# Moving the output product to the head of the next step, and reordering four engines' queues, in a gated cross-attention block

**Profile.** How to read it: one execution, slowest core, us unless ns; L and a number is a source line. 1 busy time by engine, 2 the same in 40 slices (tenths; PEclk the granted TensorE clock), 3 DMA queues, 4 the chain that set the end, 5 groups by cost and what they waited for, 6 DMA issues and landing times.

```text
span 1655.7 us, 31460 instructions
## 1 busy us (share of the span) xinstructions
PE 1305.4 (79%) x9594; PEld 992.8 (60%) x9640; DVE 1077.5 (65%) x2203; ACT 1047.9 (63%) x1742; POOL 653.1 (39%) x724
## 2 busy tenths in 40 slices
PE   4787877887778788787788787878735888899998
PEld 3666666666656666665566666667522444466665
DVE  3765565666555666665556566655525999788887
ACT  4665666666666666665666666665525666577776
POOL 5334333333343333333433333333218876133332
PEclk9998899889988988999889889998857999999999
DMA  3222223222322232223222322232113332144444
GB/s 96 77 76 78 71 78 92 71 75 79 85 77 70 77 93 70 75 81 84 77 70 78 92 70 75 82 90 84 56 54 113 115 102 88 41 138 152 152 152 153
DMA packets 155145, 146.60 MB, mean 89 GB/s; under 512 B 41952, under 2 KB 142560, under 8 KB 155104
## 3 DMA queue, kind: packets, MB, share of 16 engines
q1 hardware_dynamic: 155104, 146.08, 29.9%
HBM read 78.39 MB, written 34.60 MB: 68 GB/s over the span
## 4 chain that ended last, share of the span: by engine, by line
issue 33%; PE 24%; POOL 15%; DMA 9%; SPq 8%; DVE 8%; ACT 2%; POOLq 1%; DVEq 0%; ACTq 0%
PE psum L912 9%; DMA r_rows<-r_dram 6%; PE psum L941 6%; SPq L325 4%; POOL o_f L472 4%; DVE acc_max L1139 4%; PE psum L725 3%; POOL o_lo L476 3%; PE psum L727 2%; PE psum L726 2%; POOL xres L442 2%; DMA x_dram<-xres 2%; POOL xn L460 2%; DVE rden_c L1041 1%; POOL ln_rs L452 1%
## 5 line engine op out<-in xcount | busy, mean ns | idle before, releaser
L1027 DVE TENSOR_REDUCE m_neg<-psum 128x4 f32<-128x480 f32 x512 | 324.3, 654 | 100.7 <-PE psum L805 93.1
L598 ACT ACTIVATE probs<-psum 120x512 f32<-120x512 f32 x512 | 290.2, 592 | 22.1 <-PE psum L835 10.6
L834 PE MATMUL psum<-q_pair,kh_hi 128*120 128x256 f32 x1024 | 282.0, 297 | 3.2 <-DVE x_max L1045 1.3
L725 PE MATMUL psum<-w_hi,o_hi 128*128 128x256 f32 x256 | 97.0, 379 | 234.7 <-POOL o_lo L476 234.5
L912 PE MATMUL psum<-xqT,w1q 128*128 (+1 forms) x978 | 249.1, 383 | 26.6 <-DVE acc_max L1139 18.4
L835 PE MATMUL psum<-q_max,kh_lo 80*120 80x256 f32 x1024 | 269.5, 284 | 0.0
L472 POOL TENSOR_TENSOR o_f<-od,r_rows 128x512 f32<-128x512 f32 x64 | 81.2, 1269 | 389.6 <-DMA r_rows<-r_dram 282.6
L834 PEld LDWEIGHTS psum<-q_pair,kh_hi 128*120 128x120 f32 x1024 | 188.2, 184 | 61.2 <-ACT probs L598 42.0
L725 PEld LDWEIGHTS psum<-w_hi,o_hi 128*128 128x128 f32 x256 | 66.1, 258 | 249.3 <-issue 188.4
L713 ACT ACTIVATE h_i<-psum,hid_bias,hid_scale 128x512 int16<-128x512 f32 x256 | 178.4, 779 | 55.3 <-PE psum L912 45.4
L805 PE MATMUL psum<-kh_hi,q_pair 128*128 128x480 f32 x512 | 203.5, 398 | 12.4 <-DVE m_neg L1027 12.3
(11 more groups left out here) (149 smaller groups left out, 2876.3 us busy)
## 6 DMA issues: line engine op xcount, KB each, us to landing
x_t<-x_dram SPq DMA_DIRECT2D x64, 512.0 KB, 4.2
x_t<-in_x SPq DMA_DIRECT2D x64, 256.0 KB, 4.3
r_rows<-r_dram SPq DMA_DIRECT2D x128, 128.0 KB
x_dram<-xres SPq DMA_DIRECT2D x64, 256.0 KB, 5.0
out<-y_t SPq DMA_DIRECT2D x32, 512.0 KB, 3.2
kh_hi<-k_hi_n SPq DMA_DIRECT2D x256, 60.0 KB, 2.8
od<-od SPq DMA_DIRECT2D x64, 128.0 KB, 2.0
ctx_t<-in_ctx SPq DMA_DIRECT2D x32, 240.0 KB, 5.4
```

The source lines that it names most:

```text
L598: act.activation(probs[0:KEYS, c, hl:hl + 2], bank[B_ST[p % 2]][0:KEYS].rearrange("k (e s) -> k e s", e=2), ACT.Exp, scale=SCALE).then_inc ...
L725: pe.matmul(dst, left[0], right[0], start=first, stop=False)
L834: pe.matmul(dst, kh_hi[:, r // 2, h, j, r % 2, c], q_pair[:, r, c, h], start=True, stop=False)
L1027: dve.tensor_reduce(m_neg[:, par, t, h:h + 4], bank[B_S[u % 2]][:, 0:HH * KEYS].rearrange("p (h k) -> p h k", h=HH), AX.X, ALU.max, negate ...
```

**Old kernel.**

| | us |
|---|---|
| median of 3 runs (lowest, highest) | 1658.78 (1658.43, 1663.2) |
| the profiled execution's own time | 1657.5 |
| its span | 1655.7 |
| TensorE busy, matmuls (share) | 1305.4 (79%) |
| VectorE busy | 1077.5 (65%) |
| ScalarE busy | 1047.9 (63%) |
| GpSimd busy | 653.1 (39%) |
| TensorE's mean granted clock | 0.902 of full |

**Task.**

```python
# x (64, 256, 256), ctx (64, 120, 256), 16 heads of 16
q = split_heads(layernorm(x) @ Wq + bq)
k = split_heads(ctx @ Wk + bk)
v = split_heads(ctx @ Wv + bv)
P = softmax(q @ k.T / 4)
O = merge_heads(P @ v)
x = x + tanh(g_xattn) * (O @ Wo + bo)
x = x + tanh(g_ffn) * quantized_ffn(layernorm(x))      # 256 -> 1024 -> 256
```

**Patch.** The output product of batch i-4 now stands in step i behind queries, transposed maxima and value projection, where that of batch i-3 stood at the end of the step before; it uses bank 0 in place of bank 4. The transposed maxima go behind the next queries, and ScalarE's max_rows to the head of its step. On VectorE the reciprocal of the denominators stands ahead of the wait for the output product. On the DMA queue the spread of the reciprocals is issued ahead of the key transfers, and the denominators ahead of the store. Keys, inputs, the second normalised half, and the low parts of queries, inputs and keys are placed in other rounds.

```diff
--- before.py
+++ after.py
@@ -176,7 +176,7 @@
         psum = keep.enter_context(nc.psum_tensor("psum", [P, 8, 512], F32))
         bank = [psum[:, i, :] for i in range(8)]
         B_XT, B_K, B_Q, B_V, B_MT = 0, 0, 1, 6, 7
-        B_S, B_ST, B_O, B_OP = (2, 3), (4, 5), (6, 7), 4
+        B_S, B_ST, B_O, B_OP = (2, 3), (4, 5), (6, 7), 0
 
 
         w_loaded = [sem(f"w_loaded{i}") for i in range(4)]
@@ -306,11 +306,8 @@
             load_column(b1_c, b1, ffn_bias_loaded)
             load_column(b2_c, b2, ffn_bias_loaded)
 
-            def keys_high_spread(pair, par, b):
-                if isinstance(pair, int):
-                    sp.wait_ge(k_hi, pair + 1)
-                if later(b, 3):
-                    sp.wait_ge(st_done_p, b * PAIRS - 2 * PAIRS)
+            def keys_high_spread(pair, par):
+                sp.wait_ge(k_hi, pair + 1)
                 for j in range(HH):
                     for g in range(2):
                         sp.dma_start(kh_hi[g * HALF + DK * j:g * HALF + DK * (j + 1), par, :, j].bitcast(F32).rearrange("x h b c k -> x h (b c k)"),
@@ -350,22 +347,22 @@
                 if exists(i, -3):
                     reciprocals_saved(i - 3, other)
                     odd_heads_moved(other, halved(r, turn, -3))
+                if exists(i, -3):
+                    reciprocals_spread(i - 3, other, halved(r, turn, -3))
                 if exists(i, 0):
                     keys_low_spread(i, halved(r, turn, 0), r // 2, par, par)
-                if exists(i, -3):
-                    reciprocals_spread(i - 3, other, halved(r, turn, -3))
                 if exists(i, 1) and r % 2 == 1:
-                    keys_high_spread(halved(r, turn, 1), ((r + 1) // 2) % 2, i + 1)
+                    keys_high_spread(halved(r, turn, 1), ((r + 1) // 2) % 2)
                 if exists(i, -1) and exists(i, 3):
                     sp.wait_ge(xres_ready, i)
                     load_x(i + 3, slot(r, 3))
                 if r % 2 == 0 and exists(i, 4):
                     sp.wait_ge(ct_lo, halved(r, turn, 2) + 1)
                     load_ctx(i + 4)
+                if exists(i, -2):
+                    denominators(i - 2, par)
                 if exists(i, -4):
                     store(i - 4, r)
-                if exists(i, -2):
-                    denominators(i - 2, par)
                 if isinstance(i, int) and i == 2:
                     sp.wait_ge(wlo, 4)
                     sp.dma_start(w1_raw, w1.rearrange("(c p) d -> p c d", p=P)).then_inc(w1_loaded, 16)
@@ -631,26 +628,28 @@
 
             def step(i, r, turn):
                 par, other = r % 2, 1 - r % 2
+                if exists(i, -1):
+                    max_rows(i - 1, other)
                 if exists(i, 1):
                     queries_high(i + 1, slot(r, 1))
                 for p in range(PAIRS):
                     if exists(i, -1):
                         exp_pair(i - 1, p)
+                    if p == 1 and exists(i, 2):
+                        second_normalised(i + 2, par, slot(r, 2))
                     if p == 1 and exists(i, -2):
                         heads_kept(i - 2, par, 1, od_second)
                     if p == 3 and exists(i, 2):
-                        second_normalised(i + 2, par, slot(r, 2))
-                    if p == 3 and exists(i, 2) and r % 2 == 0:
-                        keys_high(halved(r, turn, 2), r // 2, turn)
+                        inputs_high(i + 2)
                     if p == 3 and exists(i, 0):
                         for h in range(2):
                             queries_high_again(i, r, par, h)
                     if p == 5 and exists(i, -3):
                         o_high(i - 3)
-                    if p == 5 and exists(i, 2):
-                        inputs_high(i + 2)
                     if p == 6 and exists(i, -1):
                         heads_kept(i - 1, other, 0, od_first)
+                if exists(i, 2) and r % 2 == 0:
+                    keys_high(halved(r, turn, 2), r // 2, turn)
                 if r % 2 == 1 and exists(i, 3):
                     context_high(halved(r, turn, 3), ((r + 3) // 2) % 2)
                 if isinstance(i, int) and i == -1:
@@ -659,21 +658,19 @@
                     act.activation(w_raw[:, 3], w_raw[:, 3], ACT.Copy, scale=tanh_x[:]).then_inc(gwo, 1)
                     act.wait_ge(gwo, 1)
                     act.activation(w_hi[:, 3], w_raw[:, 3], ACT.Copy).then_inc(whi, 1)
-                if exists(i, 0):
-                    max_rows(i, par)
 
             batches(act, step)
 
 
             act.wait_ge(wT_done, 1)
-            act.activation(w1q[:], psum[:, 0:2].bitcast(BF16), ACT.Copy).then_inc(wT_ready, 1)
+            act.activation(w1q[:], psum[:, 2:4].bitcast(BF16), ACT.Copy).then_inc(wT_ready, 1)
 
 
             act.wait_ge(var2_ready, 1)
             act.activation(tmp3[:], tmp2[:], ACT.Sqrt).then_inc(root2_ready, 1)
             act.wait_ge(wT_done, 2)
             act.activation(w2q[:].rearrange("p f (c d) -> p c f d", c=CH),
-                           psum[:, 2:4].bitcast(BF16).rearrange("p c (f d) -> p c f d", d=P), ACT.Copy).then_inc(wT_ready, 1)
+                           psum[:, 4:6].bitcast(BF16).rearrange("p c (f d) -> p c f d", d=P), ACT.Copy).then_inc(wT_ready, 1)
             act.wait_ge(round_s, 2)
 
 
@@ -733,11 +730,9 @@
             pe.wait_ge(masks_ready, 1)
 
             def weights_transposed():
-                pe.wait_ge(q_lo, BATCH)
-                pe.wait_ge(xt_lo, BATCH)
-                pe.wait_ge(k_lo, BATCH // 2)
                 pe.wait_ge(max_done_u, BATCH * UNITS)
-                for half_w, (src, dst_bank) in enumerate(((w1_int, 0), (w2_int, 2))):
+                pe.wait_ge(exp_done_p, BATCH * PAIRS)
+                for half_w, (src, dst_bank) in enumerate(((w1_int, 2), (w2_int, 4))):
                     pe.wait_ge(w_int, half_w + 1)
                     for c in range(2):
                         for f in range(FC):
@@ -764,8 +759,7 @@
                 if isinstance(b, int) and b == 0:
                     pe.wait_ge(wlo, 3)
                 pe.wait_ge(ct_lo, pair + 1)
-                if later(b, 1):
-                    pe.wait_ge(xt_lo, b)
+                pe.wait_ge(xt_lo, b + 1)
                 for m in range(CH):
                     for c in range(CH):
                         last = split_product(bank[B_K][:, m * 2 * KEYS:(m + 1) * 2 * KEYS].rearrange("p (b k) -> p b k", b=2),
@@ -783,9 +777,11 @@
                 last.then_inc(v_done, 1)
 
             def inputs(b, pair):
-                pe.wait_ge(k_lo, pair + 1)
                 if later(b, 1):
+                    pe.wait_ge(k_lo, pair + 1)
                     pe.wait_ge(xt_lo, b)
+                if later(b, 6):
+                    pe.wait_ge(x2_done, b - 5)
                 pe.wait_ge(xn_ready, b + 1)
                 pe.wait_ge(xn_second, b + 1)
                 for t in range(QT):
@@ -823,8 +819,6 @@
                     pe.wait_ge(m_ready, b + 1)
                     pe.wait_ge(q_again, b * 2 + 2)
                     pe.wait_ge(kh_lo_landed[par], 64 * nth + 64)
-                    if later(b, 3):
-                        pe.wait_ge(x2_done, b - 2)
                 if p >= 2 or later(b, 1):
                     pe.wait_ge(exp_done_p, b * PAIRS + (p - 1))
                 c = p // 4
@@ -851,12 +845,12 @@
                                          probs[0:KEYS, c, 2 * j + g], start=True, stop=True, tile_position=(0, ROWS * j))
                 last.then_inc(pv_done_h, 1)
 
-            def output(b):
+            def output(b, pair):
                 if isinstance(b, int) and b == 0:
                     pe.wait_ge(wlo, 4)
                 pe.wait_ge(o_lo_b, b + 1)
-                if exists(b, 2):
-                    pe.wait_ge(exp_done_p, b * PAIRS + (3 * PAIRS - 1))
+                if exists(b, 5):
+                    pe.wait_ge(k_lo, pair + 1)
                 else:
                     pe.wait_ge(x2_done, b)
                 for t in range(QT):
@@ -870,24 +864,25 @@
                 par, other = r % 2, 1 - r % 2
                 if exists(i, 1):
                     queries(i + 1)
+                if exists(i, -1):
+                    maxima_transposed(i - 1, other)
+                if exists(i, 1):
                     values_projected(i + 1, halved(r, turn, 1), ((r + 1) // 2) % 2, (r + 1) % 2)
+                if exists(i, -4):
+                    output(i - 4, halved(r, turn, 1))
                 for p in range(PAIRS):
                     if p == 2 and exists(i, -2):
                         values(i - 2, slot(r, -2), 1)
-                    if p == 4 and exists(i, 2) and r % 2 == 0:
-                        keys(halved(r, turn, 2), ((r + 2) // 2) % 2, i + 2)
-                    if p == 6 and exists(i, 2):
-                        inputs(i + 2, halved(r, turn, 2))
+                    if p == 4 and exists(i, 2):
+                        inputs(i + 2, halved(r, turn, 1))
```

(62 more changed lines are left out.)

**Forecast.** The prediction took TensorE, in program order, and its wait for o_lo as the bound; of 295 us at most (225 waits, 70 slow matmuls) it expected 2.7 x 64, about 173 us, off: 1486 us, range 1410 to 1565.

**Outcome.** New time over old: 0.8661, so faster.

| | before | after |
|---|---|---|
| median, us | 1659.65 (4 runs) | 1437.24 (4 runs, 1434.97 to 1442.59) |
| span of the profiled execution | 1655.7 | 1433.2 |
| TensorE's mean granted clock | 0.902 of full | 0.971 |

The ratio is 0.8661, with a 95% interval of 0.8633 to 0.869: 222 us came off, where 173 were forecast, and the time lies within the range that was given.

What follows compares the result with a forecast made beforehand.

Steps and rivals of the forecast that it cites:

- One wait of TensorE, shortened by two terms that add: TensorE's wait for o_lo, 155.0 us between 200 and 1000 us: new product place about 2.4 us, reciprocal chain 2.56 us.
- TensorE's undisturbed step: TensorE's step without the long wait: 16.06 us between two queries, about 14.8 at full clock, keeping its small waits.
- 15.5 us a batch: Expected batch length after the change, against 18.2 us before: 2.7 x 64, about 173 us saved.
- The chain's issue: On the DMA queue: the reciprocal chain comes out from behind the key transfers, 2.56 us of issue.
- The slow clock behind the wait: TensorE's slow matmuls, output and queries, behind some 30 waits: about 2.3 us each, 70 us, within 295 us at most.
- o_lo some 1.5 us late in every second batch: GpSimd's order stays, so in every second batch o_lo ends some 1.5 us after the output product wants it.
- ScalarE's wait for the shift: GpSimd, late by o_lo, hands the shift late to ScalarE, which wants it after the second exponential; no separate size.
- The way to slower: VectorE might stall on denominators behind twelve key transfers, say 10.2 us against 9.2 gained a pair: 1690 us; slower 0.05.

**Why the prediction's time came out, and where its working did not hold.**

**The main cause** is the shorter way from the softmax denominators to the normalised output: the spread of the reciprocals is issued ahead of four key transfers, and the reciprocal no longer waits for an output product. With both undone and all the rest of the change kept the kernel took 1695.68 us, 2.2% more than before the change; with the two alone, in the old kernel, 1559.91 us, 6.0% less. The rest of the change, the new place of the output product with its bank and the other moves, pays only on top of them: from 1559.91 to 1437.24 us. That this last part is the new place and not one of the other moves was not measured by itself.

**One wait of TensorE, shortened by two terms that add.** The forecast named the wait of the output product for o_lo (the low part of the normalised output, which GpSimd writes), 155.0 us of 800, as what binds. It set against it 2.4 us by the new place and 2.56 us of key issue by the shorter chain, and put no gain on the reciprocal's release from the product, which alone is worth 75 us: with only the reciprocal put back behind the product the kernel took 1512.02 us. The two terms do not add; this step failed. With the chain left as before and the rest of the change made, that wait fell from 127.4 us in 26 waits to 35.6 in 17, in the same 650 us, and the kernel became slower. The wait was the last link of a loop, and the waits of TensorE, ScalarE and VectorE in the kernel before, 200 to 850 us, show more of it:

```profile
PE psum L725 <- POOL o_lo L476: 127.4, 26, 7.2
...
ACT o_hi L611 <- POOL o_f L472: 55.9, 31, 3.0
...
DVE rden_c L1041 <- PE psum L727: 117.6, 36, 5.9
```

In each of the 36 steps of that stretch the reciprocal was released by the output product, and in 26 of them the product waited for o_lo, which comes, through r_dram, r_rows, o_f and o_hi, from the reciprocal ahead of it (in odd steps behind the context's low part as well). When the reader of o_lo moves later, the product ends later, and so does the next reciprocal; the slack goes round the loop, and the idling turns up elsewhere. ScalarE stood in front of o_hi for 159.6 us in 35 waits (55.9 in 31 before the change), and TensorE for od, a copy that ScalarE makes behind o_hi, for 69.4 us in 35: its waits listed for the stretch sum to 131.1 us, where they were 143.8 before.

On the shorter chain the new place does about what was forecast. With the chain's two moves alone TensorE waited 4.3 us for o_lo in every second step (81.7 us in 19 waits), and with the whole change 1.5 us: 2.8 us less, for 2.4. The 4.3 us were no longer the reciprocal's: ScalarE's o_hi waited for nothing in the steps shown, and GpSimd took o_lo only behind the context's low part, as the forecast had it.

**The time itself** came out near because most of it is the length of TensorE's undisturbed step, 14.8 of the 15.5 us a batch, and only the rest hangs on these two terms. Such a length holds whatever takes the wait away, so the time does not bear out the account of how; that the change held the reciprocal's release, without which these terms fall short, was luck for the forecast.

**The chain's issue.** Four key transfers, 2.6 us of issue, put back in front of the spread cost 127 us (1564.18 us against 1437.24), 2.0 us for each of 64 batches, and with the reciprocal behind the product as well 184 us (1695.68 against 1512.02). Not all of the 2.6 us comes off: in the even step shown here r_rows is issued 2.33 us behind the reciprocal's start, in an even step before the change 4.49 us, which is 2.16 us less. After the change the chain still touches the path. Its timeline, one even step:

```profile
512.20 0.55 DVE L1037 RECIPROCAL rden_c<-den_c 64x64 f32<-64x64 f32 x1 [0.15 <-DVE ln_bn L978]
...
514.53 1.20 SPq L342 DMA_DIRECT2D r_rows<-r_dram  x2
...
520.54 1.28 POOL L469 TENSOR_TENSOR o_f<-od,r_rows 128x512 f32<-128x512 f32 x1 [4.39 <-DMA r_rows<-r_dram]
...
521.86 0.63 ACT L608 ACTIVATE o_hi<-o_f 128x512 fp32r<-128x512 f32 x1 [1.61 <-POOL o_f L469]
...
526.61 0.54 DVE L1037 RECIPROCAL rden_c<-den_c 64x64 f32<-64x64 f32 x1
```

ScalarE still waits 1.61 us for o_f here, so a longer chain holds it longer. The next reciprocal comes 14.41 us after this one, released by VectorE's own order and no longer by the product. The Trainium skill, page "Perfetto Trace Analysis", section "Optimization Strategy", advises to find what ends an engine's gaps and then to make that dependency start sooner or complete faster. The runs agree: with the gap's reader moved (and the other moves made) the kernel took 1695.68 us, and with the gap's source started sooner as well 1437.24.

**The slow clock behind the wait.** The forecast counted about 70 us for it at most, 2.3 us behind each of some 30 waits. Over 200 to 850 us the granted clock rose from 0.89 to 0.99 of full, so this held in kind; its share of the gain was not measured by itself. The 2.3 us are a little low by the trace of the kernel before: product and transposes took 3.01 us behind a wait and 1.57 without one, the queries 2.61 and 1.51, together 2.5 us more.

**o_lo some 1.5 us late in every second batch.** It is: 33.2 us in 22 waits, 1.5 us each. ScalarE's wait for the shift (a value of the input's normalisation), also named, is 6.7 us in 13 waits over 650 us, and small.

**15.5 us a batch.** This term was too large: by the starts of the output products between 400 and 640 us, fifteen steps average 14.98, where the kernel before averages 18.31 over twelve. The forecast took 14.8 us, read from an even step, for every undisturbed step, but only even steps hold the key product. By the same starts the seven even steps took 14.6 to 16.1 us and the eight odd ones, their wait for o_lo taken off, 13.1 to 13.6. The 0.5 us a batch make 33 of the 49 us by which the forecast was too high; of the rest about 7 us come from the step before the change, 18.31 us where 18.2 were taken, and about 9 us fell outside the 64 steps so counted (64 x 3.33 is 213 of the 222 us).

**The way to slower.** The forecast named VectorE, with the reciprocal first in its order and twelve key transfers ahead of the denominators on the DMA queue. The reciprocal is not first: the statistics of x stand ahead of it, and the stall is there, for x and not for the denominators, 75.3 us in 22 waits over 650 us. It did not make the kernel slower, and nothing was gained without it: with both transfers issued ahead of the keys in odd steps it vanished, and the kernel took 1460.53 us, 1.6% more than the change as made.

**What to carry to other kernels.**

A steady wait on the busiest engine may be one link of a loop across steps: follow what it waits for until the same engine comes up again. If it does, moving the reader may only hand the wait on, as here; shorten the chain or cut a link first, then move the reader. Put short transfers on such a chain ahead of bulk transfers on the same queue: some 2.6 us of issue cost 127 us here. And when a step length is read off one step, see that it holds the work of the average step.

**What the runs showed of the hardware.**

The granted clock did not follow the length of a wait alone. In the kernel after, TensorE waited 1.53 us for o_lo at one output product and 2.27 us two products on. The windows view of the 3.70 us behind each shows full clock and a mean of 0.55, the number before the last two:

```profile
511.30:515.00 3.70, 3.64 (x34) 3.17 (x38) 3.02 (x12) 2.00 (x5) 2.54 (x7) 1.00 0.23 77
541.30:545.00 3.70, 3.70 (x18) 3.62 (x19) 1.74 (x9) 0.55 (x2) 2.95 (x6) 0.55 0.13 41
```

So far the longer wait has the lower clock. With the load of x and the denominators moved ahead of the keys it is the other way: a wait of 1.77 us was followed by 3.60 us at a mean of 0.53, about the lower of the two levels, 1.2 of 2.4 GHz, and a wait of 2.44 us by 3.60 us at full clock:

```profile
461.60:465.20 3.60, 3.60 (x34) 3.15 (x38) 1.61 (x7) 1.70 (x4) 3.44 (x6) 1.00 0.28 95
```

The even step behind the wait of 2.44 us took 14.5 us, behind that of 1.77 us 16.0. The Trainium skill, page "TensorE: Matmul & The Clock Gate", section "Part 1: The HAM clock gate", names half and full rate as the two states; these rows fit that.
